# Reordering VectorE's maxima, a tree of maxima and an input split at the ends of four passes

### Which function is being tuned?

```python
for block in (L0, L1, L2):
    shift1, scale1, gate1, shift2, scale2, gate2 = split(silu(c) @ W_ada + b_ada, 6)
    h = layernorm(x) * (1 + scale1) + shift1
    q, k, v = heads(h @ W_qkv + b_qkv)            # 16 heads of 9; L2 also normalises q and k
    x = x + gate1 * (softmax(q @ k.T / 3) @ v @ W_proj + b_proj)
    h = layernorm(x) * (1 + scale2) + shift2
    x = x + gate2 * mlp(h)                        # 144 -> 576 -> 144; L1: 4 experts, the best 2 mixed by their gates
U, _ = qr(P)                                      # P is 144 x 64
z = x @ U
x = x + (z @ expm(A(c)) - z) @ U.T
```

### What was edited?

- In passes with four experts, a group after the fifth that has only one pair of scores (group 6) now has that pair's scores and maximum in its first third and not in its last: on VectorE ahead of the normalisation of unit u + 3 and of the QR step.
- In the same passes, in group 7, the split of the modulated input (`cut_input`) now comes after the second tree of maxima and not before it.
- The filler products ahead of the transposition of the maxima are 4 and not 6 in these passes.
- In the ninth pass (u = 8) GpSimd's product of W2 and the gate (`gated_mlp`) comes in group 7 and not 6, after the QR step of that group.

```diff
--- before.py
+++ after.py
@@ -79,7 +79,8 @@
 
         counts = (0, 2, 1, 2, 1, 1, 1, 0) if mlp_end(u) > 3 else (0, 1, 2, 2, 1, 1, 1, 0)
         n, first = counts[g], sum(counts[:g])
-        done = ((0, 0, 0, 0), (0, 0, 0, 1), (0, 1, 1, 2))[n]
+        alone = mlp_end(u) > 3 and g > NE + 1
+        done = ((0, 0, 0, 0), (0, 1, 1, 1) if alone else (0, 0, 0, 1), (0, 1, 1, 2))[n]
         return range(2 * (first + done[i]), 2 * (first + done[i + 1]))
 
     ODD_AT = {4: (0, 4), 7: (4, 8)}
@@ -131,7 +132,7 @@
         if u <= B:
             return {"s": {(2, 0): 2, (5, 2): 8, (6, 2): 6} if u >= 1 else {}, "t3": 8, "nm": 8, "proj": 0}
         if u <= 2 * B:
-            return {"s": {}, "t3": 6 if u == B + 1 else 2, "nm": 6, "proj": 2}
+            return {"s": {}, "t3": 6 if u == B + 1 else 2, "nm": 4, "proj": 2}
         return {"s": {(1, 2): 4} if u == NU - 2 else {}, "t3": 6, "nm": 4, "proj": 4}
 
 
@@ -909,7 +910,7 @@
                         third_parts(u + 2)
                     if u < NU and g == (GATED_AT[0] if u else GATED_FIRST):
                         gated_projection(u)
-                    if u < NU and g == GATED_AT[1] and EXPERTS[u // B] == 1:
+                    if u < NU and g == GATED_AT[1] + several(u) and EXPERTS[u // B] == 1:
                         gated_mlp(u)
                     if u < NU:
                         for name in rotation_jobs(u, g)[1]:
@@ -1629,7 +1630,7 @@
                         if u == NU:
                             rotate_input(2)
                             rotate(2)
-                    if g == H // 2 - 1 and u + 3 < NU:
+                    if g == H // 2 - 1 and u + 3 < NU and not several(u):
                         cut_input(u + 3)
                     for i in range(3):
                         if u + 1 < NU:
@@ -1637,6 +1638,8 @@
                                 maxima(u + 1, h)
                             if i == 0 and g in ODD_AT:
                                 odd_maxima(u + 1, *ODD_AT[g])
+                        if i == 0 and g == H // 2 - 1 and u + 3 < NU and several(u):
+                            cut_input(u + 3)
                         if g == 1 and i == 0 and u >= 1 and (u - 1) // B == 1:
                             mlp_gates(u - 1)
                         if g == 2 and i == 1 and 2 * B <= u + 2 < NU:
```

### Where does the old version spend its time?

One profiled execution on the slowest core, in us unless ns is written; L12 is line 12 of the kernel. 1 busy time (PEld: TensorE's weight loads), 2 busy tenths in 40 slices (PEclk: granted clock), 3 DMA queues, 4 the chain that ended last, 5 costly groups with the idle time before them and its releaser, 6 DMA issues.

```text
span 623.6 us, 12203 instructions
## 1 busy us (share of the span) xinstructions
PE 498.8 (80%) x4052; PEld 335.5 (54%) x4052; DVE 436.0 (70%) x1397; ACT 321.3 (52%) x461; POOL 279.9 (45%) x662
## 2 busy tenths in 40 slices
PE   7687777776887688799688878968996887798886
PEld 5453254454564455567456545645674554555554
DVE  7756788788788787864765875686867577655452
ACT  2445536336246355278458727764874284363521
POOL 4540667667467666635425452454436253110100
PEclk9875689789688988789799959988998799998999
DMA  6637337112002011020000110020002002000000
GB/s 175 171 88 220 83 86 209 43 31 67 16 22 68 1 45 44 8 70 12 1 2 2 38 49 2 2 68 21 1 9 78 2 2 73 15 2 2 1 11 28
DMA packets 47519, 29.11 MB, mean 47 GB/s; under 512 B 6036, under 2 KB 45534, under 8 KB 47332
## 3 DMA queue, kind: packets, MB, share of 16 engines
q1 hardware_dynamic: 46486, 27.90, 16.0%
q10 hardware_dynamic: 972, 0.44, 0.3%
HBM read 22.28 MB, written 5.94 MB: 45 GB/s over the span
## 4 chain that ended last, share of the span: by engine, by line
DVE 32%; PE 30%; POOL 18%; issue 14%; ACT 3%; DMA 1%; SPq 1%; POOLq 0%; DVEq 0%; ACTq 0%
PE D L2093 4%; PE A L2070 4%; PE O L1896 3%; DVE Pt L1364 3%; POOL qsc L859 3%; DVE vb L1501 3%; DVE sc L1325 3%; POOL qsc L864 2%; DVE nm L1315 2%; POOL rstd L809 2%; PE D L1793 2%; POOL qsc L863 2%; DVE xh L1249 2%; PE D L2106 2%; POOL qsc L865 2%
## 5 line engine op out<-in xcount | busy, mean ns | idle before, releaser
L1096 ACT ACTIVATE PT<-A 128x1024 f32<-128x1024 f32 x96 | 98.2, 1023 | 55.5 <-PE A L1882 54.9
L1717 PE MATMUL D<-ident 128*128 128x128 f32 x512 | 84.9, 325 | 20.7 <-DVE nm L1315 20.3
L999 ACT CAST sc<-D 128x512 bf16<-128x512 f32 x96 | 56.1, 585 | 75.9 <-PE D L1844 71.4
L1717 PEld LDWEIGHTS D<-ident 128*128 128x128 f32 x512 | 75.6, 231 | 33.3 <-DVE nm L1315 24.2
L857 POOL TENSOR_SCALAR qsc<-vb 64x1 f32<-64x1 f32 x64 | 19.2, 300 | 149.3 <-DVE vb L1501 149.3
L1315 DVE TENSOR_REDUCE nm<-D 128x2 bf16<-128x512 f32 x96 | 66.0, 692 | 15.7 <-PE D L1844 12.2
L2070 PE MATMUL A<-h2T,W 128*128 128x256 f32 (+1 forms) x240 | 73.8, 399 | 1.5 <-ACT G L1031 1.4
L1844 PE MATMUL D<-KS,QS 54*128 54x256 bf16 x352 | 37.2, 290 | 36.5 <-DVE nm L1315 28.4
L1896 PE MATMUL O<-PT,V 128*32 128x256 f32 x768 | 64.4, 458 | 1.0 <-ACT PT L1096 0.5
L1364 DVE SCALAR_TENSOR_TENSOR Pt<-vb,qsc,Pt 64x143 f32<-64x143 f32 (+31 forms) x64 | 34.5, 538 | 32.2 <-POOL qsc L866 32.0
L809 POOL TENSOR_TENSOR rstd<-ve,mhalf 128x2 f32<-128x2 f32 x24 | 16.8, 699 | 77.8 <-DVE ve L1241 77.8
(11 more groups left out here) (284 smaller groups left out, 1034.0 us busy)
## 6 DMA issues: line engine op xcount, KB each, us to landing
parts_scratch<-parts SPq DMA_DIRECT2D x36, 144.0 KB
QS<-parts_scratch SPq DMA_DIRECT2D x144, 36.0 KB
KS<-parts_scratch SPq DMA_DIRECT2D x132, 36.0 KB
W<-in_L_cond_w_dram SPq DMA_DIRECT2D x10, 288.0 KB
gates<-gates_scratch SPq DMA_DIRECT2D x3, 576.0 KB, 6.4
W<-in_L_cond_W_dram SPq DMA_DIRECT2D x1, 1134.0 KB
WF<-in_L_cond_w_dram SPq DMA_DIRECT2D x5, 216.0 KB
x<-in_x_dram SPq DMA_DIRECT2D x4, 144.0 KB, 3.7
```

The source lines that it names most:

```text
L999: release(nc.scalar.copy(sc[:, h // 2, :, :], D(name)[:, :].rearrange("p (n k) -> p n k", n=NT)), name)
L1096: release(nc.scalar.activation(PT[:, n % NPT, :, :], A(name)[:, :, :], ACT.Exp, scale=SCALE), name)
L1717: mm(into, ident[:, :], ident[:, :], start=True, stop=True)
```

### How long did it take before?

| | before |
|---|---|
| median of 3 runs | 628.94 us (628.24 to 630.02) |
| profiled execution, own time | 626.47 us |
| its span | 623.6 us |
| mean granted TensorE clock | 0.889 |
| TensorE busy | 498.8 us (80%) |
| VectorE busy | 436.0 us (70%) |
| ScalarE busy | 321.3 us (52%) |
| GpSimd busy | 279.9 us (45%) |
| chain that ended last | VectorE 32%, TensorE 30%, GpSimd 18%, issue 14% |

### Faster or slower?

The kernel now needs 1.6% less time.

The kernel now takes 619.23 us (median of 4 runs, 617.89 to 620.08) against 629.48 us (628.24 to 630.50) beside it: a ratio of 0.9836, 95% interval 0.9809 to 0.9863, or 10.3 us less. The profiled execution took 618.97 us, span 616.3 us. Its partner of before took 626.47 us, faster than the four runs of before that the 10.3 us are counted from; the two traces differ by 7.5 us, not by 10.3. In the two later rounds of runs the kernel before had medians of 628.41 us (13 runs, 625.98 to 630.12) and 626.75 us (14 runs), so 626.47 us is no outlier, and the size of the gain is less sure than its direction.

What follows compares the result with a forecast made beforehand. The prediction took VectorE to bound the ends of the four passes touched: 3.6 us from the sixth to eighth, 3.3 us from the ninth, less 1.0 us for stages other engines bound, 5.9 us in all, so 623.0 us (620.3 to 626.8).

Steps and rivals of the forecast that it cites:

- two deductions: Ninth pass and whole kernel: 1.0 us off for the moved product, another 1.0 us for stages that other engines bound.
- the sum for the ninth pass: Ninth pass's end: about 4.3 us gained, less 1.0 us for the moved product, leaving 3.3 us.
- its deduction for the moved product: Ninth pass: 1.0 us off, since GpSimd's product now runs beside the projection and ahead of the next deviation.
- a 0.82 us gap: Eighth pass's end: VectorE idles for the deviation before two normalisations; the 0.69 us maximum fits in, 0.7 us off the path.
- hidden waits: Eighth pass's end: VectorE's 0.37 us wait for modulated input and 0.32 us for values vanish; 0.2 us lost at seams.
- the ninth pass gains 4.3 us: Ninth pass's end: 1.2 us as elsewhere, 1.8 us from the product's move, and TensorE's transposition input about 1.3 us sooner.
- The named causes: Ninth pass: TensorE's transposition waits 3.73 us for the late maximum; the split's first cast is slowed beside GpSimd's product.
- The product's collision: Ninth pass: split's first cast takes 2.08 us beside GpSimd's 1.40 us product, 0.29 us undisturbed; 1.8 us gone if moved.
- The three passes were taken to be alike: Sixth and seventh pass ends assumed like the eighth, 1.2 us each, so 3.6 us for three.
- 1.0 us off because the product would run beside the projection: Ninth pass: GpSimd's moved product beside the projection and ahead of the next deviation, 1.0 us taken off the gain.
- another 1.0 us off for stages that other engines bound: No place given: 1.0 us taken off the summed gain for stages bound by other engines.
- The strongest way to the other side: Pass ends: four fillers drop the clock, product delays the deviation; 2 us lost each, about 630.5 us; slower given 0.03.

### Why was the prediction too small: the main cause and the step that failed?

The forecast was 623.0 us, 620.3 to 626.8; the time is 619.2 us, 1.1 us below that range and 10.3 us less than before. The direction and the place were right, the size was not. The four pass ends got 10.0 us shorter in the traces, and the forecast had 5.9 us. Of the 4.1 us between them, 0.2 us lie in the sixth to eighth pass (3.8 against 3.6 us), 1.9 us in the ninth (6.2 against 4.3 us), and 2.0 us were two deductions that the ends do not show. The step that failed is the sum for the ninth pass, with its deduction for the moved product: TensorE's clock was counted at nothing in it.

**The main cause.** At the ends of four passes VectorE now reduces the last tree of maxima ahead of splitting the modulated input. That one edit, alone in the kernel before, gave a ratio of 0.9888, about 7.0 of the 10.3 us; with it alone undone, the changed kernel, with its four filler products, took 627.96 us (ratio 1.0003) and had lost all its gain. The early maximum and the late product have a share of their own, and it lies in the ninth pass. In the old order and with six fillers these two gave a ratio of 0.9913, about 5.5 us; the ends of the sixth to eighth pass got no shorter by them (14.05, 14.06 and 12.83 us), the ninth fell to 12.33 us. The tree's new place alone made the first three 12.12, 12.08 and 12.04 us long, which is all that the whole change reaches there, and the ninth 14.59 us. What the two gained in the ninth hung on the fillers: with four for six that end was 14.33 us again.

Before, TensorE had its transposition of the maxima, the values, the query/key products and the projection queued behind the tree, and the tree waited behind a split that itself waited for its input. In the eighth pass the transposed maxima start 8.5 us after the statistics of the pass end with the split first, and 6.15 us after them in the new order; in the ninth it was 12.1 us before the change and 6.8 us after it. TensorE's queue then ends early enough for the projection to wait for VectorE and not the other way.

**Step: in the sixth to eighth pass the maximum fits into a 0.82 us gap and takes 0.7 us off the path; hidden waits bring it to 1.2 us a pass, 3.6 us in all.** The ends lost 0.8, 2.2 and 0.8 us, 3.8 us in all: the right sum by the wrong account, and so by luck. The gap was filled, but with the maximum late and all else changed the three ends took 12.12, 12.08 and 12.04 us against 12.10, 12.06 and 12.01. The early maximum is worth nothing there, because a QR step on GpSimd, which waits for no maximum, comes last once the tree is first: VectorE's QR update waits 0.76 us for it with the maximum early and 0.15 us with it late. The forecast counted VectorE's order alone and not who would be next in line.

**Step: the ninth pass gains 4.3 us, less 1.0 us for the moved product.** Here the size failed most: its end went from 18.52 to 12.35 us, 6.2 us. The named causes were there. The product's collision is worth 2.1 us (14.43 us with the product put back alone, 1.8 us forecast), the early maximum 0.6 us once the rest is changed. But a term was left out: the clock. In the kernel before, TensorE did the values and the query/key products of this pass at 1.2 GHz (granted clock 0.50 from 487.17 to 491.90), as this timeline of before shows, and the projection came behind them:

```profile
488.46 0.78 PE L1896 MATMUL O<-PT,V 128*32 128x256 f32 x4
489.17 1.13 PE L1793 MATMUL D<-hT,Wqkv 128*72 128x256 f32 x2
489.33 0.45 DVE L1346 STREAM_TRANSPOSE ob<-O 128x256 f32<-128x256 f32 x1 [1.09 <-PE O L1896]
...
490.31 1.06 PE L1793 MATMUL D<-hT,Wqkv 128*72 128x256 f32 x2
...
492.23 1.26 PE L2106 MATMUL D<-Wpg,oT 128*128 128x144 f32 x8
...
493.59 0.46 DVE L1339 TENSOR_TENSOR x<-x,D 128x288 f32<-128x288 f32 x1 [2.58 <-PE D L2106]
```

From the reading of the values at 489.33 to the residual sum at 493.59 it took 4.26 us, after the change 3.06 us (482.39 to 485.45): 1.2 us won that the forecast did not have. The wait for the values, 1.09 us here against 0.32 us in the eighth pass, adds 0.8 us. Together that is 2.0 us, about what the 4.3 us were short. The seventh pass hides the same term, 14.29 us before against 12.87 and 12.83 us in its neighbours, which is why it gained 2.2 us and not 0.8. The three passes were taken to be alike from one of them, and that one was a short one.

**Step: 1.0 us off because the product would run beside the projection and delay the next deviation.** It starts beside the residual sum and stretches one small addition of VectorE from 0.17 to 0.60 us, 0.4 us, and that lies behind the end of the pass. At the next residual sum nothing of it is left: that sum comes 19.84 us later in both kernels. So the moved product cost nothing that the traces show.

**Step: another 1.0 us off for stages that other engines bound.** The pass ends show no such loss, but outside them 2.7 us of the 10.0 us were given back in the two profiled executions. In the sixth pass 1.1 us went, ahead of the pass's end: TensorE did expert products at 1.2 GHz that it had done at 2.4 GHz (granted clock 0.50 against 1.00 from 274 to 276 us), and ScalarE's activation came 1.0 us later. In the tenth pass it was 0.95 us: a run of 24 filler products took 4.57 us, against 2.94 us before. A wait for a store after the eighth pass, told below, took 0.6 us. The loss in the tenth pass may well belong to the change: its two residual sums lie 25.5 to 27.2 us apart in all five traces with the tree first, and 24.6 us in two of the three with the split first (26.4 us in the third). One trace for each kernel does not settle its size, and the forecast gave no such reason for its 1.0 us.

**The strongest way to the other side: four fillers for six drop the clock and cost 2 us a pass.** It did not come, but it was no empty threat. With the split first, the changed kernel took a ratio of 1.0003 with four fillers and 0.9913 with six, 5.7 us apart; in the new order four or six made no difference (619.23 and 618.93 us). The fewer fillers were harmless only because of the new order. The price given for this way was also added up wrongly: 2 us lost against 1.2 us won in four passes is 3.2 us more than before, 632.1 us and not 630.5 us.

What stays open: why two of the four old-order ends ran at the lower clock with six fillers and not all or none. The runs show the fact and its price of 1.2 to 2.0 us an end outside the ninth pass of before, but nothing that picks the pass. How the 10.3 us divide among the parts stays rough too, since the parts overlap and the kernel before had medians from 626.75 to 629.48 us in the three rounds of runs.

### What carries over to other kernels?

When an engine with a queue of work behind it (here TensorE) waits for one of two independent jobs of another engine, do that one first, the more so if the other still waits for its own input: here that alone was worth about 7 us. Price a reordering by following the path until the next engine in line takes over, not by the sum of the idle gaps it fills: the gap of 0.82 us was filled, and in three passes nothing was won by it. And look at every instance of a repeated stage before one stands for all; a stage that takes 12.8 us here and 14.3 us there has a second term, in this kernel the clock.

### What did the hardware show that was not expected?

GpSimd and VectorE held each other up in both directions. With the product put back in group 6, VectorE's QR update, with two operands from SBUF, took 1.80 us beside GpSimd's product of 1.39 us that had begun 0.14 us earlier, against 0.30 us alone. The other way, GpSimd's power on 64x1 took 1.03 us beside the tree's halving on VectorE and 0.56 us elsewhere, while GpSimd's next step took its usual 0.18 us beside the tree's last reduction:

```profile
421.16 0.18 POOL L861 TENSOR_TENSOR qsc<-qsc 64x1 f32<-64x1 f32 x1
```

The Trainium skill, page "SBUF — State Buffer", section "Who interferes with whom", says that whichever of the two engines starts first has their shared ports for its whole instruction and the other waits, and that a tensor_reduce does not take part in this. The numbers above agree with both. One row of the kernel before does not agree with the first: the cast of the split began 0.08 us ahead of GpSimd's product (481.67 against 481.75) and was still the one held up, 2.08 us against 0.29 us.

A queue of DMA issues took 0.6 us of the 0.8 us that the eighth pass's end had gained. The transposed maxima of this pass were ready at 423.2 us, but SyncE's queue was issuing nine loads for the rotation (5.41 us) first, and the next pass's first products waited 1.83 us for the store. In the kernel before the store was issued just as late (428.60), but the pass's end came later too, and the wait is not there. With the product put back in group 6, which leaves this pass as it is, the store was issued at 426.42 and the wait was not there either; from the residual sum of the eighth pass to the ninth's statistics it took 44.19 us, against 44.81 us in the kernel after.

```profile
422.85 0.36 ACT L1017 COPY nmT<-D 16x256 bf16<-16x256 bf16 x1 [0.93 <-PE D L1872]
423.01 5.41 SPq L701 DMA_DIRECT2D Up<-skew_scratch  x9
...
428.52 1.33 SPq L656 DMA_DIRECT2D QS<-nmT  x2
...
431.10 0.39 PE L1885 MATMUL A<-QS,KS 55*128 55x256 bf16 x4 [1.83 <-DMA QS<-nmT]
```
